# Who issues the stores of the experts' results: SyncE in place of ScalarE

**Profile.** The page is one execution under the profiler, slowest core; times in us unless marked ns, Lnnn a source line. Parts: engine busy times, 40 slices in busy tenths (PEclk is TensorE's granted clock), DMA queues, the critical chain, the costliest instruction groups (busy, mean ns, idle before and its releaser), DMA issues.

```text
span 2570.7 us, 40203 instructions
## 1 busy us (share of the span) xinstructions
PE 1617.7 (63%) x13780; PEld 1079.0 (42%) x13780; DVE 1391.2 (54%) x3629; ACT 973.8 (38%) x1740; POOL 1082.3 (42%) x1177
## 2 busy tenths in 40 slices
PE   3776250687886453455788876431415678888885
PEld 2555140565664242233565554210314334545453
DVE  3556881432555677658532555552307666766646
ACT  2662010343433321220344433367763233444434
POOL 2000477775775773774775775572003000000001
PEclk9996555799987556565889997655758678998997
DMA  7995111799996121111899995110000000000001
GB/s 227 237 389 211 46 52 51 248 387 359 356 350 223 52 52 45 50 50 45 272 377 345 362 360 190 38 51 22 0 0 1 1 1 1 1 1 2 2 2 33
DMA packets 276790, 352.93 MB, mean 137 GB/s; under 512 B 68624, under 2 KB 161104, under 8 KB 276432
## 3 DMA queue, kind: packets, MB, share of 16 engines
q10 hardware_dynamic: 83984, 153.13, 16.7%
q1 hardware_dynamic: 159840, 130.08, 16.4%
q0 software_dynamic: 32768, 67.17, 8.2%
HBM read 201.35 MB, written 167.51 MB: 143 GB/s over the span
## 4 chain that ended last, share of the span: by engine, by line
PE 32%; DVE 21%; POOL 13%; ACT 13%; issue 11%; DMA 8%; SPq 1%; DVEq 0%; ACTq 0%; POOLq 0%
POOL arena L1819 8%; ACT arena L980 6%; POOL slot_rows L1808 5%; PE psum L448 4%; DMA arena<-expert_blocks 3%; DMA arena<-slot_results,SLOTS 3%; PE psum L2039 3%; PE psum L1379 2%; PE psum L2029 2%; PE psum L1990 2%; PE psum L1006 2%; PE psum L1360 2%; PE psum L432 2%; DVE X L1789 2%; DVE XN L590 1%
## 5 line engine op out<-in xcount | busy, mean ns | idle before, releaser
L1808 POOL DMA_INDIRECT slot_rows<-arena,SLOTS x512 | 515.4, 1007 | 330.9 <-issue 330.9
L1819 POOL DMA_INDIRECT arena<-slot_results,SLOTS x512 | 492.2, 961 | 247.2 <-issue 149.2
L1778 DVE COPY arena<-psum 128x512 f32<-128x512 f32 x288 | 195.6, 689 | 388.6 <-PE psum L2039 266.0
L1862 ACT ACTIVATE arena<-psum 128x512 f32<-128x512 f32 x288 | 172.0, 597 | 492.6 <-PE psum L1990 379.2
L169 POOL TENSOR_SCALAR rstd<-mv 128x4 f32<-128x4 f32 x32 | 6.8, 213 | 691.4 <-DVE mv L577 691.1
L1990 PE MATMUL psum<-ident,arena 128*128 128x128 f32 x1152 | 208.8, 309 | 91.5 <-DMA arena<-slot_rows 90.1
L2039 PE MATMUL psum<-arena 64*128 64x128 f32 x2304 | 224.3, 317 | 50.2 <-DVE arena L1778 50.1
L2029 PE MATMUL psum<-arena 128*64 128x128 f32 x2304 | 205.8, 303 | 39.5 <-DMA arena<-expert_blocks 38.9
L1789 DVE SCALAR_TENSOR_TENSOR X<-arena,WEIGHTS,X 128x128 f32<-128x128 f32 x512 | 180.0, 353 | 69.1 <-DMA arena<-slot_results,SLOTS 53.2
L2039 PEld LDWEIGHTS psum<-arena 64*128 64x128 f32 x2304 | 166.8, 203 | 104.9 <-issue 104.3
L1990 PEld LDWEIGHTS psum<-ident,arena 128*128 128x128 f32 x1152 | 134.6, 153 | 134.9 <-issue 70.7
(11 more groups left out here) (249 smaller groups left out, 3091.4 us busy)
## 6 DMA issues: line engine op xcount, KB each, us to landing
arena<-slot_rows ACTq DMA_DIRECT2D x288, 256.0 KB
slot_results<-arena ACTq DMA_DIRECT2D x288, 256.0 KB
arena<-expert_blocks SPq DMA_DIRECT2D x512, 96.0 KB
slot_rows<-zeros SPq DMA_DIRECT2D x2, 18432.0 KB, 80.4
arena<-own_blocks SPq DMA_DIRECT2D x44, 256.0 KB
slot_rows<-arena,SLOTS POOLq DMA_INDIRECT x512, 2.2
arena<-slot_results,SLOTS POOLq DMA_INDIRECT x512
expert_blocks<-in_expert_w SPq DMA_DIRECT2D x1, 7680.0 KB, 25.8
```

The costliest lines, as they stand in the source:

```text
L1778: dve.tensor_copy(YSB[:, p].rearrange("p (c h) d -> p h c d", h=2), psum[:, first:first + 2, 0:256].rearrange("p h (c d) -> p h c d", c=2) ...
L1808: pool.indirect_dma_start(out=slot_rows[h], out_offset=bass.IndirectOffsetOnAxis(ap=slots_of(t, k), axis=0), in_=XNH[:, t], in_offset=None ...
L1819: pool.indirect_dma_start(out=GATHERED[:, t % TPI, k], out_offset=None, in_=slot_results[h], in_offset=bass.IndirectOffsetOnAxis(ap=slots_ ...
L1862: act.activation(XSBT[:, g % 2], psum[:, g % 2, :], ACT.Copy).then_inc(c_xt.sem, 1)
```

**Starting point.**

- median of 3 runs: 2569.15 us (2563.97 to 2569.33)
- the profiled execution: 2572.49 us, its span 2570.7 us
- granted TensorE clock, mean: 0.761 of full speed
- busy share: PE, DVE, ACT, POOL: 63%, 54%, 38%, 42%
- moved by DMA: 352.93 MB, mean 137 GB/s
- queue q10 (ScalarE's): 153.13 MB, 16.7% of the 16 engines' span
- queue q1 (SyncE's): 130.08 MB, 16.4%
- queue q0 (GpSimd's indirect): 67.17 MB, 8.2%

**Task.**

```python
x = hidden_states.reshape(-1, H)                      # 4096 tokens, H = 128
probs = jax.nn.sigmoid(x @ router_w.T + expert_bias)
top_w, top_idx = jax.lax.top_k(probs, 8)              # 8 of 160 experts
top_w = top_w / (jnp.sum(top_w, axis=-1, keepdims=True) + 1e-09) * 2.5
combine = zeros.at[arange(T)[:, None], top_idx].set(top_w)
h1 = jax.nn.silu(jnp.einsum('th,eih->eti', x, w_gate))          # inner width 64
routed = jnp.einsum('eti,ehi->th', h1 * combine.T[:, :, None], w_down)
return routed + jax.nn.silu(x @ w_gate_shared.T) @ w_down_shared.T
```

**Patch.** ScalarE no longer issues the stores. SyncE issues them, in its own order: it brings the weights of the first four groups, then for each group it first brings the weights that go into the buffer which this group frees, and then stores the group's result. All stores of a half now come before the first weights of the next half in SyncE's program.

```diff
 def experts_scalar(act, run, h):
-            def store(g):
-                act.wait_ge(c_ysb.sem, c_ysb.at(hr, 0, g + 1))
-                act.dma_start(rows_of_group(slot_results[h], GROUP_ORDER[g]), YSB[:, g % UNROLL]).then_inc(c_st[g % UNROLL].sem, 16)
...
-                if g:
-                    store(g - 1)
-            store(GROUPS - 1)
 def experts_sync(sp, run, h):
-            sp.wait_ge(o_expert.sem, o_expert.at(run, h))
-            for m, g in enumerate(BROUGHT):
-                n, p = GROUP_ORDER[g], m % UNROLL
+            def store(g):
+                sp.wait_ge(c_ysb.sem, c_ysb.at(hr, 0, g + 1))
+                sp.dma_start(rows_of_group(slot_results[h], GROUP_ORDER[g]), YSB[:, g % UNROLL]).then_inc(c_st[g % UNROLL].sem, 16)
+
+            def bring(m):
+                n, p = GROUP_ORDER[BROUGHT[m]], m % UNROLL
...
+            sp.wait_ge(o_expert.sem, o_expert.at(run, h))
+            for m in range(UNROLL):
+                bring(m)
+            for g in range(GROUPS):
+                if g in BROUGHT and BROUGHT.index(g) + UNROLL < len(BROUGHT):
+                    bring(BROUGHT.index(g) + UNROLL)
+                store(g)
```

**Outcome.** The kernel needs nearly the same time, 0.22% more.

The changed kernel takes 2574.74 us (median of 18 runs, 2567.15 to 2579.02) against 2568.01 us for the kernel before on the same chips (18 runs, 2561.25 to 2573.72): the ratio is 1.0022, with a 95% interval of 1.0013 to 1.0032. It is slower: by 6.7 us if the medians are subtracted, by 5.7 us (3.3 to 8.2) by the ratio, which is worked out from all runs and not from the two medians.

The account below looks back on a forecast made before the run. The prediction took the passes over the experts to be bound by the always busy DMA engines. It summed 2569 - 10 + 14 + 8 = 2581 us, rounded down to 2579 us in case the backlog hides a border, range 2545 to 2625 us.

Parts of the forecast that it names:

- VectorE waits longer for late stores, 14 us: In the passes: stores stand behind a weights' group in SyncE's queue, 0.05 us lost on each of 288 groups, 14 us.
- TensorE's waits for weights: In one layer: 23.4 us before the change, forecast to grow by the loss at the borders between halves.
- ScalarE is freed, 10 us won: Evictions of the transposes: ScalarE no longer waits behind VectorE, 52.6 us in one layer; about a tenth counted, 10 us in all.
- The first weights of a half come late, 8 us lost: Two borders between halves: next half's first weights are issued only after the last store, about 4 us each, 8 us.
- Full queues hide the order: Passes over the experts: while every stretch keeps some queue filled, the changed order can neither win nor lose much.
- The way to a faster kernel: Passes: separate queues let loads land ahead, 392 GB/s instead of 348, some 20 us back, about 2552 us; chance of faster 0.35.

Follow-up runs that it names:

- the border held free: First loads and first weights of the second half wait until the first half's last stores land: changed kernel 2563.55 us, kernel before 2561.80 us.

**Why the prediction was right on the direction and on the time, and wrong on the cause.**

**The measured outcome.** Moving the stores from ScalarE's queue to SyncE's made the kernel 0.22% slower, 2574.74 against 2568.01 us, where 2579 us and "slightly slower" had been forecast, as a sum of 10 us won on ScalarE, 14 us lost on late stores, and 8 us lost at the two borders between halves. The direction and the border's order of size held. That the time came out close is in good part luck: a gain of 10 us and a loss of 14 us, of which the runs show neither, nearly cancelled in the sum, and the 8 us that were left rest on a reason that was wrong.

**The main cause: after the last work of a first half its last stores land later, and the gather that waits for them paces the second half.** This explains 3.1 us of the 5.7 to 6.7 us by the traces; that it is most of the loss is likely from the runs with the border changed, but not settled. Timelines of the border in the first experts' layer; first the kernel before:

```profile
629.66 0.66 PE L2029 MATMUL psum<-arena 128*64 128x128 f32 x8
630.50 2.16 ACTq L1873 DMA_DIRECT2D slot_results<-arena  x3
...
632.85 2.85 ACTq L1857 DMA_DIRECT2D arena<-slot_rows  x4
637.78 0.99 POOL L1819 DMA_INDIRECT arena<-slot_results,SLOTS  x1 [16.02 <-DMA slot_results<-arena]
637.83 1.11 PE L1990 MATMUL psum<-ident,arena 128*128 128x128 f32 x4 [6.31 <-DMA arena<-slot_rows]
```

and the changed kernel:

```profile
623.78 8.06 SPq L1903 DMA_DIRECT2D slot_results<-arena  x8
...
628.78 0.66 PE L2033 MATMUL psum<-arena 128*64 128x128 f32 x8
...
629.64 1.88 ACTq L1857 DMA_DIRECT2D arena<-slot_rows  x4
...
638.55 0.98 POOL L1819 DMA_INDIRECT arena<-slot_results,SLOTS  x1 [17.23 <-DMA slot_results<-arena]
```

In the kernel before, ScalarE could issue the next half's loads only at 632.85 us, after the last three stores, and in the same queue behind them. In the changed kernel ScalarE is free at once: it issues those 1 MB of loads at 629.64 us, in a queue of their own, beside stores that are still being issued until 631.84 us. From the start of the last gate matmul of the half (L2029 and L2033 above) to GpSimd's first gather it took 8.12 us before and 9.77 us after, and in the second experts' layer 8.06 and 9.54 us. The Trainium skill, *DMA: Bandwidth & Descriptors*, section "Queues, rings and completion order", says that each DMA engine takes turns between the queues it has work for, packet by packet; by that, loads in a queue of their own share the DMA engines with the stores, where loads behind the stores in one queue start after them. The trace agrees in part. The last two stores of the changed kernel were issued by 631.84 us; their 512 KB moved from 633.5 to 637.5 us, beside the loads, where in the changed kernel with the border held free the same 512 KB moved within 1.6 us. But first, from 632.5 to 633.5 us, SyncE's queue moved nothing, and the engines, with only loads to move, were far from full (127 GB/s from 633.0 to 633.5 us); in the second layer it paused likewise, from 1391.0 to 1392.0 us. Taking turns does not explain that pause, and its cause stays open. No run held back the loads alone, so that they are what delays the stores is argued from these times and not tested by itself.

Why that moment counts, and TensorE's restart does not, is in the chain of waits from 640 to 820 us, the second half of the first layer, first in the kernel before and then in the changed kernel:

```profile
by line: POOL arena L1819 56.1%; issue 20.4%; DMA arena<-slot_results,SLOTS 16.2%; DVE X L1789 2.6%; PE psum L2039 1.6%; DMA slot_results<-arena 1.2%; PE psum L2029 0.9%; DVE arena L1778 0.8%; PE psum L1990 0.6%; POOLq L161 0.1%; DVEq L1785
by line: POOL arena L1819 32.8%; DMA slot_results<-arena 14.5%; issue 13.6%; DMA arena<-slot_results,SLOTS 12.9%; PE psum L2043 6.2%; PE psum L2033 5.0%; PE psum L1994 3.9%; SPq L1899 3.1%; DVE arena L1778 2.7%; DMA arena<-expert_blocks 2.6
```

GpSimd's gather of the first half (L1819) makes 56.1% of that stretch in the kernel before, and the gathers' landing 16.2%; in the changed kernel it is 32.8% and 12.9%, with 14.5% for stores. In the second layer the gather makes 46.4% before and 59.5% after (1405 to 1575 us). So it paces the half for the greater part, and not at every moment. VectorE adds up the first half's rows at fixed places among its copies of the second half, and waits there for the gather, about 10 us for each of 16 tiles (8 gathers each, one every 1.26 us). So the second half ends nearly a fixed time after the gather begins. In the trace of every kernel run here, for the two layers ("held back" means that the loads and weights of the second half wait until the last stores of the first have landed):

| kernel | median, us | last gate matmul of first half to first gather, us | first gather to last gate matmul of second half, us |
|---|---|---|---|
| before, next half held back | 2561.80 | 5.79, 5.76 | 172.0, 172.1 |
| changed, next half held back | 2563.55 | 5.76, 5.75 | 174.1, 174.4 |
| before | 2568.01 | 8.12, 8.06 | 175.3, 172.6 |
| before, six result buffers | 2569.86 | 8.20, 8.12 | 171.9, 172.6 |
| changed, six result buffers | 2571.98 | 10.73, 10.61 | 171.4, 174.7 |
| changed | 2574.74 | 9.77, 9.54 | 174.1, 174.2 |
| changed, store ahead of weights | 2575.36 | 10.53, 9.69 | 174.4, 171.7 |
| changed, next weights ahead of the last stores | 2584.42 | 15.64, 16.18 | 174.8, 175.1 |

The last column stays within 171.4 and 175.3 us while the one before it goes from 5.8 to 16.2 us, and the medians follow that one nearly in order; only the changed kernel with six buffers stands out, with a longer gap and a lower median than the changed kernel, a difference that the intervals do not settle. Bringing the next half's weights ahead of the last stores added 6.3 us a layer to the gap, 12.5 us in all, and 10 us to the time of the changed kernel; holding loads and weights until the stores had landed took 7.8 us from the two gaps of the changed kernel and 9 us (by the ratios; 11 us by the medians) from its time, though TensorE restarted 5 us later. These two changes of the gap are well above the scatter of the last column, about 4 us; the 1.5 to 1.7 us at each border that lie between the kernel before and the changed one are below it.

**How much of the loss that is.** The gaps of the changed kernel are 3.1 us longer than those of the kernel before (1.65 + 1.48), of 5.7 to 6.7 us measured. With the border made alike by the hold, the two kernels differ by 1.75 us by their medians and 0.5 us by their ratios, with intervals of about 2.5 us on each. So most of the loss is probably the border's, but a rest of 3 us elsewhere is not excluded. The first halves show no loss: from the first transpose to the last gate matmul they took 170.2 and 170.4 us before, and 169.7 and 167.7 us after. In these two traces that gain of 3.2 us makes up for the longer gaps, and from the first transpose to the last gate matmul a layer takes 353.6 and 351.1 us before and 353.5 and 351.5 us after; the loss in the medians is therefore not seen there as a whole. Between the two held kernels the time from gather to end is 2.2 us a layer longer in the changed one (174.1 and 174.4 against 172.0 and 172.1 us). Whether late stores in the second half make that, and a part of the loss, no run tells.

**Term by term.** "VectorE waits longer for late stores, 14 us": the wait did grow, from 118.1 to 223.6 us over both layers, but it replaced other waits in a stretch where the DMA engines are full. With the store issued ahead of the weights the wait was back at 119.1 us and the time unchanged (2575.36 us); with six result buffers it was 9.3 us and the time 2.8 us less, within the runs' uncertainty. This is the step that failed: a wait was priced by itself, although it had been said in the same breath that such waits mostly change places. TensorE's waits for weights, which were to grow from 23.4 us in the first layer, fell to 15.7 us. The Trainium skill, *DMA: Bandwidth & Descriptors*, section "Issuing engines are not separate DMA queues", has transfers of all issuing engines run on the same 16 DMA engines, so that the issuer changes only the time to issue; by that a pass should take as long as before, and the trace agrees as far as it goes, with 33.1% of the engines' span for the two queues in both kernels and first halves that are not longer.

"ScalarE is freed, 10 us won": the wait of ScalarE for VectorE vanished (52.6 us in one layer), but its idle time before the evictions of the transposes did not fall (492.6 us before, 504.8 us after), as it waits for TensorE instead. The first halves, shorter by 0.5 and 2.7 us, leave room for a gain of some 3 us, not of 10, and with the border held free they differ by 0.1 us the other way and 1.9 us this way. What ScalarE gains at the border, its early loads, seems to be what delays the last stores.

"The first weights of a half come late, 8 us lost": they do, TensorE waited 3.23 and 4.13 us for them, but this lies off the path that sets the end: with the hold it started the half still later, and the kernel was faster. Bringing them early, the cure by that reason, took the kernel to 2584.42 us, 10 us more. The border was rightly named as a place of loss, for a reason that was wrong.

"Full queues hide the order": right inside the passes, and that the change is as small as 0.22% is probably owed to it. The way to a faster kernel, DMA engines that move 392 GB/s where they moved 348, did not open: from 730 to 780 us they moved 350 GB/s. (Its 20 us off 2569 us give 2549 us and not the 2552 us named.)

**What to carry to other kernels.**

Where the DMA engines are full, do not price a wait that grew; ask first which transfer somebody off the busy path is waiting for, here the last store of a half, for which the gather waits that paces the next 175 us. In this kernel the order within one queue worked like a priority: loads behind the last stores held the gather up less (8.1 us from the last gate matmul) than loads beside them (9.7 us), and loads and weights behind a wait least of all (5.8 us). Holding back the next stage's transfers for the 3 us that the last stores need gained 3.6 to 5.6 us in the kernel before, although it starts that stage later.

**What was not expected of the hardware.**

The last stores of a half need about 3.1 us from the last copy to the gather when nothing runs beside them, 5.5 us with the next half's weights already in SyncE's queue and its loads behind the stores (632.3 to 637.78 us), and 7.1 us with the loads beside them (631.5 to 638.55 us); in the second layer 5.4 and 6.9 us. In the last case the stores' queue stood still for about 1 us with stores issued, loads moving in the other queue and the engines far from full. And a wait of 224 us in total could be taken away almost wholly with an effect of 2.8 us, which the intervals do not tell from nothing.
